# Weight loads inside the norms, 8 KB rows for q and k, and the split of the maxima on GpSimd

**Profile.** The page is one execution under the profiler, slowest core; times in us unless marked ns, Lnnn a source line. Parts: engine busy times, 40 slices in busy tenths (PEclk is TensorE's granted clock), DMA queues, the critical chain, the costliest instruction groups (busy, mean ns, idle before and its releaser), DMA issues. The chain is left out here.

```text
span 1722.7 us, 21882 instructions
## 1 busy us (share of the span) xinstructions
PE 1404.5 (82%) x7738; PEld 787.3 (46%) x7738; DVE 1021.0 (59%) x2006; ACT 637.5 (37%) x1366; POOL 404.5 (23%) x362
## 2 busy tenths in 40 slices
PE   2268888879949967994799999997899868968998
PEld 1113223357623325663466666676444345643443
DVE  3468778664346875434598989862344466533544
ACT  1624434542213343221376766750412103214121
POOL 3112223325520002462243433310300001113000
PEclk9569889979979996997899999997899978958999
DMA  1421120050123205013011111102000010020000
GB/s 48 87 60 20 21 39 2 2 220 18 36 91 110 87 24 220 14 39 110 21 30 28 29 26 32 26 14 65 0 1 0 24 47 1 1 64 1 1 0 24
DMA packets 46088, 72.40 MB, mean 42 GB/s; under 512 B 10857, under 2 KB 27850, under 8 KB 45218
## 3 DMA queue, kind: packets, MB, share of 16 engines
q1 hardware_dynamic: 43298, 65.86, 13.4%
q0 software_dynamic: 2688, 5.21, 1.1%
HBM read 48.47 MB, written 14.29 MB: 36 GB/s over the span
## 5 line engine op out<-in xcount | busy, mean ns | idle before, releaser
L2300 ACT ACTIVATE pt<-st 128x512 f32<-128x512 f32 (+1 forms) x192 | 90.2, 522 | 129.6 <-PE st L2211 82.7
L186 PE MATMUL tp<-ident,xn 128*128 128x128 f32 x128 | 35.5, 433 | 123.9 <-DVE xn L119 123.9
L1860 ACT ACTIVATE prob<-sc,nmax 128x512 f32<-128x512 f32 (+3 forms) x256 | 131.6, 526 | 12.3 <-DVE nmax L1909 12.3
L1921 DVE TENSOR_SCALAR prob<-prob,inv 128x512 f32<-128x512 f32 (+3 forms) x256 | 128.2, 553 | 3.4
L1909 DVE TENSOR_REDUCE nmax<-sc 128x2 f32<-128x1024 f32 (+3 forms) x128 | 102.3, 819 | 35.0 <-PE sc L1811 34.7
L440 DVE TENSOR_TENSOR su<-sg,pu 128x512 f32<-128x512 f32 x78 | 53.6, 687 | 115.5 <-ACT sg L379 115.5
L1870 ACT ACTIVATE probT<-tp 128x1024 f32<-128x1024 f32 (+1 forms) x96 | 84.7, 882 | 88.2 <-PE tp L1821 88.2
L315 PE MATMUL po<-hid,Wd 128*128 128x512 f32 x208 | 110.5, 613 | 7.6 <-DVE hid L444 7.6
L304 PE MATMUL pa<-xnT,Wg 128*128 (+1 forms) x208 | 111.7, 620 | 4.8 <-ACT su L367 4.1
L2364 POOL TENSOR_TENSOR pt<-pt,weight 128x256 f32<-128x256 f32 x64 | 67.2, 1051 | 191.7 <-ACT pt L2300 191.7
L305 PE MATMUL pu<-xnT,Wu 128*128 (+1 forms) x208 | 109.9, 611 | 0.0
(11 more groups left out here) (348 smaller groups left out, 2889.2 us busy)
## 6 DMA issues: line engine op xcount, KB each, us to landing
vb<-v_rows SPq DMA_DIRECT2D x32, 256.0 KB, 5.1
shifted<-plain SPq DMA_DIRECT2D x128, 64.0 KB
Wg<-in_ff_wg SPq DMA_DIRECT2D x2, 2048.0 KB
Wu<-in_ff_wu SPq DMA_DIRECT2D x2, 2048.0 KB
Wd<-in_ff_wd SPq DMA_DIRECT2D x2, 2048.0 KB
outbox<-zeros SPq DMA_DIRECT2D x8, 512.0 KB, 5.0
back<-outbox SPq DMA_DIRECT2D x8, 512.0 KB, 5.9
qs<-parts_q SPq DMA_DIRECT2D x48, 64.0 KB
```

The costliest lines, as they stand in the source:

```text
L1860: ins = nc.scalar.activation(prob[:, s % 3, e, at:at + w], sc[:, s % 2, e, at:at + w], ACT.Exp, bias=nmax[:, s % 3, e, i:i + 1], accum_out ...
L1921: ins = nc.vector.tensor_scalar(p, p, inv[:, s % 3, e, i:i + 1], None, ALU.mult)
L2300: nc.scalar.activation(pt[:, p % 2, e, u * T:u * T + w], st[:, n % 3, 0:w], ACT.Exp).then_inc(expd.sem, 1)
```

**Old kernel.**

| What | Value |
|---|---|
| Time, median of 3 (lowest to highest) | 1720.87 us (1720.54 to 1725.89) |
| Profiled execution | 1724.53 us, its span 1722.7 us |
| Granted TensorE clock, mean | 0.895 of full speed |
| Busy: PE / DVE / ACT / POOL | 1404.5 / 1021.0 / 637.5 / 404.5 us |
| DMA | 46088 packets, 72.40 MB; 27850 of them under 2 KB |
| First copy of q, layer 1 (L2312) | at 44.88 us, ACT idle 5.19 us before it, until GpSimd had filled V |
| Layer 1, split of q and k, last batch (L261) | starts at 80.80 us, takes 1.23 us |

**Reference program.**

```python
x = x + attn_a0(norm(x))   # layer 1: attention with a decay, 16 heads of 8
x = x + moe0(norm(x))      # layer 2: 7 experts + 1 shared, top 2, capacity (norms a second time, with gain)
x = x + attn_b0(norm(x))   # layer 3: recurrent mixing, 16 heads of 8
x = x + moe0(norm(x))      # layer 4: as layer 2
x = x + attn_a1(norm(x))   # layer 5: multi-query attention, 16 heads of 64
x = x + moe1(norm(x))      # layer 6: 8 experts + 1 shared, top 2, no capacity
x = x + attn_b1(norm(x))   # layer 7: retention, 8 heads
x = x + moe1(norm(x))      # layer 8: as layer 6
```

**Modification.** There are seven edits. (1) The opening: 1/3 of the initial counts of the semaphores is written by each of TensorE, ScalarE and VectorE instead of all by SyncE; X comes in four pieces, each waited for by its batch; the constants are loaded during the first norm. (2) In every layer the weight loads are issued inside the block of the norm, and the blocks that only loaded or waited are gone; small weights are waited for where they are first used. (3) In the norm ScalarE's copies follow each root instead of all four roots. (4) q and k go through DRAM in a layout with rows of 8 KB, loaded by 12 transfers per batch instead of 24; the rows of ones come by DMA, not by two GpSimd fills; V is filled in the opening. (5) Batch 1 is loaded in the first three groups, later batches a third per group. (6) GpSimd splits the maxima, with `nmax` doubled, and VectorE normalises results at the start of a step. (7) X is stored batch by batch inside the last layer.

```diff
-def norm_transpose(nc, S, X, xnT, ident, twice=False, gain=None, shift=None, xn=None, logits=None, Wr=None):
+def norm_transpose(nc, S, X, xnT, ident, twice=False, ..., Wr=None, load=None, pad=None, came=None, here=None):
...
+                    if came is not None:
+                        dve.wait_ge(came[b].sem, came[b].at(16))
...
+        if load is not None:
+            block.sync(load)
...
-            for b in range(B):
-                act.wait_ge(var_ready.sem, var_ready.at(b + 1))
-                nc.scalar.activation(sd[:, b, :], ve[:, b, :], ACT.Sqrt).then_inc(std_ready.sem, 1)
-            for b in range(B):
+            root(0)
+            for b in range(1, B):
+                root(b)
+                copy(b - 1)
+            copy(B - 1)
...
 # routed_experts, in the last layer only
+                for c in range(B):
+                    sp.wait_ge(added.sem, added.at(c + 1))
+                    store(sp, c)
...
 # load_parts, RUNS = ((0, 3), (3, 2), (5, 1)): one call loads one run of products
+    first, many = RUNS[run]
+    for e in range(2):
+        rows = slice(64 * e + first * A_HD, 64 * e + (first + many) * A_HD)
+        sp.dma_start(qs[rows, b % 2, :, :].rearrange("p h t -> p (h t)"),
+                     parts_q[b, e, 0:many, :, :].rearrange("c d n -> (c d) n")).then_inc(loaded[b % 2].sem, 16)
+        sp.dma_start(ks[rows, b % 2, :, :].rearrange("p h t -> p (h t)"),
+                     parts_k[b, e, run, :, :].unsqueeze(0).broadcast_to([many, A_HD, A_PAIRS * T])).then_inc(loaded[b % 2].sem, 16)
...
 # decay_heads, SyncE
-            for b in range(B):
-                sp.wait_ge(parts_cut.sem, parts_cut.at(b + 1))
...
+            send_parts(0)
+            send_parts(1)
+
+            sp.wait_ge(cut_stored[0].sem, cut_stored[0].at(PER_STORE))
+            for run in range(len(RUNS)):
+                load_parts(sp, S, 0, run, qs, ks, parts_q, parts_k)
+            send_parts(2)
+            send_parts(3)
...
 # decay_heads, GpSimd
-            for slot in range(2):
-                nc.gpsimd.memset(ks[:, slot, :, :], 1.0).then_inc(padded.sem, 1)
-            nc.gpsimd.memset(V[:, :, :, :], 1.0).then_inc(padded.sem, 1)
...
+            def cut(g):
+                pool.wait_ge(maxed.sem, maxed.at(6 * (g + 1)))
+                if g:
+
+                    pool.wait_ge(turned.sem, turned.at(g))
+                value = nmax[:, g % 2, :, :, :]
+                own.link(nc.gpsimd.tensor_copy(ncut[:, 0, :, :, :], value))
+                own.link(nc.gpsimd.tensor_tensor(rest[:, :, :, :], value, ncut[:, 0, :, :, :], ALU.subtract))
+                own.link(nc.gpsimd.tensor_copy(ncut[:, 1, :, :, :], rest[:, :, :, :]))
+                nc.gpsimd.tensor_tensor(ncut[:, 2, :, :, :], rest[:, :, :, :], ncut[:, 1, :, :, :], ALU.subtract).then_inc(cut_ready.sem, 1)
+                pool.wait_ge(cut_ready.sem, cut_ready.at(g + 1))
...
+            for p in steps:
+                if p == -1:
+
+                    mask_tables()
+                if 0 <= p + 1 < PAIRS:
+                    weigh(p + 1)
+                if ahead(p) and (p + AHEAD) % 2:
+                    cut((p + AHEAD) // 2)
...
 # decay_heads, VectorE
+                if tokens(p - 1) is not None:
+                    normalise(tokens(p - 1))
                 if ahead(p):
                     largest(p + AHEAD, 0)
                 if 0 <= p + 1 < PAIRS:
                     weigh(p + 1, 0)
-                if tokens(p - 1) is not None:
-                    normalise(tokens(p - 1))
...
-                    if (p + AHEAD) % 2:
-                        cut((p + AHEAD) // 2)
```

In the norms' layers the edit is the same everywhere; this is ffn0:

```diff
-        with nc.Block() as block:
-            @block.sync
-            def _(sp):
...
-                sp.wait_ge(small.sem, small.at(32))
+        def load(sp):
+            sp.dma_start(gb[:, :], D["ff0_gb"]).then_inc(small.sem, 16)
+            sp.dma_start(Wr[:, :], D["ff0_wr"]).then_inc(small.sem, 16)
...
+                       load, here=(small.sem, small.at(32)))
```

More of the change, by code:

```diff
@@ L100, in stand_alone, with norm_transpose @@
     engine.sem_inc(signal.sem, 1)
-def norm_transpose(nc, S, X, xnT, ident, twice=False, gain=None, shift=None, xn=None, logits=None, Wr=None):
+def norm_transpose(nc, S, X, xnT, ident, twice=False, gain=None, shift=None, xn=None, logits=None, Wr=None, load=None, pad=None, came=None, here=None):
     scale, offset = (1.0 + EPS, EPS * EPS) if twice else (1.0, EPS)
@@ L161, in _, with root, copy @@
         def _(act):
-            for b in range(B):
+            def root(b):
                 act.wait_ge(var_ready.sem, var_ready.at(b + 1))
                 nc.scalar.activation(sd[:, b, :], ve[:, b, :], ACT.Sqrt).then_inc(std_ready.sem, 1)
-            for b in range(B):
+            def copy(b):
                 act.wait_ge(turned.sem, turned.at(b + 1))
+                if here is not None and b == 0:
+                    act.wait_ge(*here)
                 dst = xnT[:, b * T:(b + 1) * T]
@@ L176, in score @@
                 pe.wait_ge(entered.sem, entered.at(b + 1))
+                if here is not None and b == 0:
+                    pe.wait_ge(*here)
                 for t in range(b * TPB, (b + 1) * TPB):
@@ L802, in capacity_block, with retention_project @@
         stored[half].passed(PUT * puts(half))
-def retention_project(nc, S, xnT, W, qT, kT, VG):
+def retention_project(nc, S, xnT, W, qT, kT, VG, here):
     with ExitStack() as ctx:
@@ L813, in retention_project, with _ @@
         block = ctx.enter_context(nc.Block())
+        @block.sync
+        def _(sp):
+            sp.wait_ge(*here)
         @block.tensor
@@ L1249, in retention @@
-        made.passed(1)
+        small = S["small"]
+        first = (("wqk", "re_wqk"), ("bqk", "re_bqk"), ("wv", "re_wv"), ("wg", "re_wg"), ("xq_cos", "xq_cos"), ("xq_sin", "xq_sin"),
+                 ("xk_cos", "xk_cos"), ("xk_sin", "xk_sin"))
+        then = (("wp", "re_wp"), ("bp", "re_bp"), ("decays", "decays"), ("parity", "parity"), ("kdec", "kdec"), ("qdec", "qdec"),
+                ("same_head", "same_head"), ("chunk_decay", "chunk_decay"), ("centre", "centre"))
+        def load(sp):
+            for n, key in first:
+                sp.dma_start(W[n][:, :] if len(W[n].shape) == 2 else W[n][:, :, :], D[key]).then_inc(big.sem, 16)
+            for i, key in enumerate(("re_bv", "re_bg")):
+                sp.dma_start(W["bvg"][:, i, :], D[key].broadcast_to([P, 256])).then_inc(big.sem, 16)
+            for n, key in then:
+                sp.dma_start(W[n][:, :] if len(W[n].shape) == 2 else W[n][:, :, :], D[key]).then_inc(small.sem, 16)
+            sp.wait_ge(big.sem, big.at(16 * (len(first) + 2)))
@@ L1250, in retention, with pad @@
+        def pad(pool):
+            nc.gpsimd.memset(W["one"][0:1, :], 1.0).then_inc(made.sem, 1)
+            pool.wait_ge(made.sem, made.at(1))
         with ExitStack() as inner:
             xnT = Room(nc, inner).sb("xnT", [P, B * T])
[L1252 to L1259, removed]
+            norm_transpose(nc, S, X, xnT, ident, load=load, pad=pad)
+            made.passed(1)
+            big.passed(16 * (len(first) + 2))
+            retention_project(nc, S, xnT, W, qT, kT, VG, (small.sem, small.at(16 * len(then))))
+            small.passed(16 * len(then))
@@ L1283, in recurrent, with load @@
                  (mean, "head_mean"), (init, "rw_init"))
[L1284 to L1290, removed]
-        n_loads = len(loads)
-        norm_transpose(nc, S, X, xnT, ident)
+        n_loads = len(loads)
+        def load(sp):
+            for dst, key in loads:
+                d = dst[:, :] if len(dst.shape) == 2 else dst[:, :, :] if dst is not init else dst[:, :, 0]
+                sp.dma_start(d, D[key]).then_inc(big.sem, 16)
+        norm_transpose(nc, S, X, xnT, ident, load=load)
         dx, lerp = room.sb("dx", [P, B, T]), room.sb("lerp", [P, B, T])
@@ L1944, in mqa_heads, with project_turned @@
         s.passed(n)
-def project_turned(nc, S, X, YT, W, KT):
+def project_turned(nc, S, X, YT, W, KT, here):
     with ExitStack() as ctx:
@@ L1981, in attention_mqa @@
         wo = room.sb("wo", [P, KT, P])
-        big = S["big"]
+        big, small = S["big"], S["small"]
         with ExitStack() as inner:
@@ L1988, in attention_mqa, with load @@
             tables = {n: iroom.sb(n, [P, T]) for n in ("cos", "sin", "k_cos", "k_sin")}
[L1989 to L2004, removed]
+            def load(sp):
+                sp.dma_start(wk[:, :, :], D["mq_wk"]).then_inc(big.sem, 16)
+                sp.dma_start(wv[:, :], D["mq_wv"]).then_inc(big.sem, 16)
+                for n in ("k_cos", "k_sin", "cos", "sin"):
+                    sp.dma_start(tables[n][:, :], D["rope_" + n]).then_inc(big.sem, 16)
+                sp.dma_start(wq[:, :], D["mq_wq"]).then_inc(big.sem, 16)
+                sp.dma_start(wo[:, :, :], D["mq_wo"]).then_inc(small.sem, 16)
+                sp.wait_ge(big.sem, big.at(7 * 16))
+            norm_transpose(nc, S, X, xnT, ident, load=load)
```

(149 more changed lines are left out.)

116 lines of the change are left out of this document (45 added, 71 removed).

**Effect.** Faster: a run takes 5.1% less time than it did.

The changed kernel took 1634.78 us (median of 4, 1627.83 to 1636.28) beside 1720.70 us of the kernel before (median of 4, 1719.71 to 1725.89). The ratio is 0.9487, 95% interval 0.9454 to 0.9520. The gain is 85.9 us; 1641 us was forecast.

A forecast was written before the change was run, and what follows sets the result against it. The prediction took the time as a row of stages, the change acting where one engine alone holds each. Terms 13 + 18 + 17 + 16 + 12 + 8 + 3 = 87 us, less 7, gave 1641 us, between 1618 and 1666 us.

The forecast's parts named there:

- layer 1's pipeline: Groups of layer 1: maxima split off VectorE and results normalised earlier save 1.2 us per group over 14 groups, 17 us.
- the gaps ahead of the norms: Ahead of the norms: 16 us of issues now covered by norms, plus 12 us of small-weight waits in four experts' layers.
- the start of layer 1: Norm to first maximum: no wait for V's fill, 8 KB rows landing sooner, last batch's split out of the way; 18 us.
- Opening: Program start: with counts split and X alone waited for, the norm starts near 9 instead of 22.55 us; about 13 us.
- Router scores of four layers: Experts' layers: earlier copies in the norm draw the last router scores forward, 2 us each, 8 us.
- Store at the end: End of the kernel: storing X by batch saves about 3 us.
- Weights now late: Experts' layers: weights arriving late, together with a lower granted clock, take 7 us off the gain.
- The weight tables: Start of layer 1: they still end about the same distance from the norm, capping the gain there at 18 us.
- the counter-case: Denser TensorE work lowers the clock from 0.895 to about 0.835, adding about 100 us: 1735 us; chance of slower 0.015.

**Why the prediction was right, and where three of its steps were not.**

The kernel went from 1720.70 to 1634.78 us, 85.9 us less; 87 us less 7 was forecast. Faster was right, and the mechanism, idle time at points where one engine holds the others, was right in kind. That the sum came so near is partly luck, since its errors cancel: the gain in layer 1's pipeline and the gaps ahead of the norms were sized about a third and a fifth too small, the start of layer 1 was forecast at 1.6 to 1.9 times what came, and part of the reasons given was wrong. The table sets the forecast beside the measured terms. They are differences between rows of the trace before (span 1722.7 us) and the two traces of the changed kernel (spans 1626.0 and 1633.9 us).

| Term | Forecast | Measured |
|---|---|---|
| Opening: norm starts earlier (22.55 to 8.30 us) | 13 | 14.3 |
| Norm to first maximum of layer 1 (59.5 to 48.2 or 49.9 us) | 18 | 11.3 or 9.6 |
| Pipeline, first to last first maximum (226.6 to 199.6 or 200.8 us) | 17 | 27.0 or 25.8 |
| Gaps ahead of seven norms (38.1 to 2.6 us) | 28 | 35.5 |
| Router scores of four layers (17.5 to 15.2 us each) | 8 | 9 |
| Store at the end (last addition's start to the end: 6.4 to 3.9 us) | 3 | 2.5 |
| Weights now late (a new wait of TensorE for Wd, layers 2 and 4) and clock | -7 | -9.1 or -9.3, the waits alone |

The measured terms add up to 90.5 us for the first trace and 87.4 us for the second; the spans fell by 96.7 and 88.8 us. The rest was not assigned.

**The main cause** is idle time removed at points where one engine held all others, and layer 1 has most of it. From the start of the program to the start of layer 2's norm the kernel took 350.2 us before, and 294.2 us (first trace) or 295.9 us (second) after. That is 54 to 56 of the 86 us. Half of it, 26 to 27 us, is layer 1's pipeline over the heads, and some 23 us of that come from two edits: VectorE reads the results in the shared PSUM slot before its other work, and GpSimd splits the maxima. With both undone the kernel took 1654.97 us instead of 1635.01 us and the pipeline 223.2 us instead of 200.8 us; it had taken 226.6 us. The rest of the 86 us is mainly the gaps ahead of the norms: with the weight loads of layers 2 to 8 put back in front of the norms and all else kept as changed, the kernel took 1657.76 us beside 1635.01 us, 22.8 us of the gain.

**The opening** was right, and nearly to size. SyncE issued X at 0.74 us instead of 9.57, now that three other engines write the counts, and the norm starts at 8.30 us, while most constants are issued from 11.78 us on. This is read from the rows; no run put the opening back, and what each of its edits is worth is not shown.

**The pipeline's term was too small, and its reason was the wrong one of two.** The prediction held a group to be nearly all VectorE's work and gave the split of the maxima 1.3 us of it, with 1.2 us of a group as the gain of both edits over 14 groups. But VectorE was busy in only 11.75 us of a group of 13.47 us, and TensorE in 11.69 us. A steady group, one away from the borders of the batches, in fact fell by 1.79 us, from 13.47 to 11.68, in which TensorE is busy for 11.63 us. Six of the fifteen intervals from group to group are steady ones, which is 10.7 us of the 26 to 27; the rest lies in the start and in the groups at the borders of the batches. The granted clock in a steady group was 1.00 before and after the change and in the three runs that follow, so it explains none of the 1.79 us. With the split alone put back on VectorE the kernel took 1632.55 us, which the intervals do not tell from 1635.01 (ratios 0.9476 and 0.9471), though the group grew to 12.46 us. With the results alone normalised late again it took 1650.23 us, with a group of 13.17 us, and with both back 1654.97 us and 13.48 us. So reading the results first is worth 15 to 22 us and the split 0 to 5, by the medians; by the traces of the pipeline alone the order is worth 16 to 19 us and the split 3 to 7 us. The row that tells it was there before the change: TensorE waited 1.73 us for the normalised results. The prediction quoted that wait and then gave it no price of its own. It costs twice, since VectorE then waits for the scores (0.81 us in the run with results late), so work taken off VectorE mostly turns into idle time.

**The start of layer 1 was too large.** The prediction had the first maximum come 18 us nearer to the norm, in part because rows of 8 KB would land sooner. It came 9.6 to 11.3 us nearer. With rows of 1 KB and twice the transfers put back alone, the first maximum came at 57.89 us instead of 58.19 us and the kernel took 1633.07 us beside 1635.01 us: the rows' length does nothing here. The Trainium skill (DMA: Bandwidth & Descriptors, Specifications) puts the least transfer for full rate at 512 B; both lengths lie above that, and the runs agree with it. The same page (Rules for kernel authors) advises to coalesce many small transfers, under 64 KB mostly overhead. Here the small ones were 64 KB each, and making 12 of 24 gained nothing. The rows show where the maximum came nearer, though no run isolated it. ScalarE's first copy of q came 22.3 us after the norm's start before the change, with ScalarE idle for 5.19 us until GpSimd had filled V, and comes 15.1 or 14.8 us after it now. And the first maximum came 5.7 us after TensorE's first scores before, because VectorE still had the last batch of q and k to split (78.08 to 82.0 us), and 1.0 us after them now. Between the copy and the scores nothing was gained: 31.4 us before, 32.2 or 34.1 us now. TensorE's wait for the first loads of k stayed at 22.2 to 25.4 us in all these traces. The weight tables, which the prediction named as the cap, did not hold the first maximum: VectorE stood idle for 13.26 us just before it, waiting for the scores. Why loads issued 10 us earlier land no earlier is open; four pairs of stores of the later batches are issued right behind them on the same queue, and the loads of k now read one piece of DRAM one to three times over, and neither was tested by itself.

**The gaps ahead of the norms** were right in kind and too small: 35.5 us instead of 28. Each was priced by its issues at 0.46 us, or, in the layers of experts, by one wait of 3 us. That held for layers 2 and 4, which lost 3.0 and 3.4 us. Layers 6 and 8, the experts without capacity, lost 5.9 us each: from the first of their six issues to the end of the last passed 5.2 and 5.1 us, and the last, a load of Wd, took 2.57 and 2.36 us to issue. Retention lost 10.2 us, 9.5 of them in its 19 issues, several of which took 0.5 to 0.7 us.

**Weights that arrive late** were forecast, and they came: TensorE waits 4.9 us for Wd in layer 2 and 4.2 us in layer 4, where it did not wait before. The larger part comes from the later issue: Wd's load went out 0.9 us before the norm's start, and now goes out 1.8 us after it. With the loads put back in front, the two waits fell from 9.1 to 3.4 us in all; that remainder goes with the norm and its scores, which are 2.3 us shorter. **The clock** did not fall as the counter-case had it. It was 0.895 before and 0.908 to 0.910 after; the stretches that went were those in which TensorE had stood idle. In layer 1 the granted clock rose from 0.85 to 0.87 or 0.88. What that gave was not isolated; TensorE's busy time fell by 9.2 us over the whole kernel.

**What to carry to other kernels.**

Where one PSUM slot passes between three engines, look first at who holds it and in what order the holder works: in a steady group of 13.48 us a read of 0.5 us moved ahead of 2.5 us of other work was worth 1.02 us, and 1.3 us of work taken off VectorE, the busiest engine, was worth 0.31 us. A block of all engines whose only work is to issue or await loads cost its whole length here, so put the loads inside the block that follows, and check which weight is then the last to land. Before rearranging data in DRAM for longer rows, change the order of the loads alone, and see whether the wait that matters moves.

**What the runs showed of the hardware.**

- Some small VectorE instructions stretch beside GpSimd. Before the change, a `tensor_scalar` over 128x16 took 3.24 us while GpSimd filled `ks`; with that fill gone the same instruction takes 0.17 us:

```profile
34.17 6.99 POOL L2349 MEMSET ks<- 128x4096 bf16 x2 [2.53 <-POOLq L2476]
...
34.47 3.24 DVE L2369 TENSOR_SCALAR dt<-drow 128x16 f32<-128x16 f32 x1 [2.75 <-DVEq L2476]
```

```profile
19.58 0.17 DVE L2428 TENSOR_SCALAR dt<-drow 128x16 f32<-128x16 f32 x1 [2.11 <-PEq L106]
```

- In the same way the cast of the maxima on VectorE took 0.61 us beside GpSimd's weighing and 0.17 us while GpSimd did nothing (at 89.16 us); GpSimd itself does that cast in 0.20 us. The Trainium skill (SBUF — State Buffer, SBUF: two separate sides) says that VectorE and GpSimd share a pair of ports, which VectorE takes in a two-port mode, or with two inputs in SBUF against a GpSimd instruction that reads SBUF, and that whichever starts first holds the pair for its whole instruction. Both pairs of numbers agree with it: the cast at 198.31 us ended at 198.92 us, and the weighing beside it, begun at 197.63 us, at 198.90 us. Not every small instruction stretched: a `tensor_tensor` over 128x16 took 0.17 us at 37.75 us and 0.18 us at 41.22 us, while GpSimd filled `ks` and then V.
- Two traces of the same changed kernel differ by 7.9 us of span (1626.0 and 1633.9), of which layer 8 has 3.3 us (181.5 and 184.8 us, granted clock 0.93 and 0.92). Gains of a few us in one stage have to be read from that stage's rows.
